# Two FFNs of 64 experts around an attention: experts two groups deep, and three gathers issued earlier

**Profiler page.** How to read it: one execution, slowest core, us unless ns; L and a number is a source line. 1 busy time by engine, 2 the same in 40 slices (tenths; PEclk the granted TensorE clock), 3 DMA queues, 4 the chain that set the end, 5 groups by cost and what they waited for, 6 DMA issues and landing times.

```text
span 733.6 us, 11994 instructions
## 1 busy us (share of the span) xinstructions
PE 549.1 (75%) x3762; PEld 415.4 (57%) x3797; DVE 439.4 (60%) x1387; ACT 292.1 (40%) x681; POOL 338.9 (46%) x386
## 2 busy tenths in 40 slices
PE   3655999996537989989899898999875069997100
PEld 3643999973335664756557474666543049996000
DVE  5993354534437585776868687677564036654098
ACT  3751233430225563646546464656541013443000
POOL 5105777505743506046555760423347715777500
PEclk9976699998857999999999999999995579999555
DMA  9992487633555958575766936170213357772398
GB/s 354 371 308 82 130 245 232 209 136 86 123 135 131 313 157 257 194 198 186 182 222 166 276 127 159 56 184 37 75 56 112 136 181 216 246 246 107 129 421 331
DMA packets 78522, 137.76 MB, mean 188 GB/s; under 512 B 8144, under 2 KB 63760, under 8 KB 76560
## 3 DMA queue, kind: packets, MB, share of 16 engines
q1 hardware_dynamic: 63120, 89.60, 39.5%
q0 software_dynamic: 15360, 47.65, 20.1%
HBM read 69.77 MB, written 67.45 MB: 187 GB/s over the span
## 4 chain that ended last, share of the span: by engine, by line
PE 34%; DVE 25%; POOL 19%; issue 11%; DMA 8%; ACT 3%; SPq 0%; POOLq 0%; ACTq 0%; DVEq 0%
PE bank L1687 8%; POOL xg L508 5%; POOL table L486 5%; POOL comb L522 4%; POOL ytab L549 4%; PE bank L1556 4%; PE bank L1543 4%; PE bank L1492 3%; PE bank L1475 3%; PE bank L1533 2%; DVE negmax L1109 2%; DMA comb<-yslot,slot 2%; DMA ytab<-ysb,IDX 2%; PE bank L1640 2%; PE bank L1466 2%
## 5 line engine op out<-in xcount | busy, mean ns | idle before, releaser
L749 ACT ACTIVATE Pr<-bank,negmax 128x128 f32<-128x128 f32 (+1 forms) x256 | 90.6, 422 | 155.6 <-DVE negmax L1109 155.4
L522 POOL DMA_INDIRECT comb<-yslot,slot x96 | 92.8, 967 | 51.4 <-issue 28.2
L486 POOL DMA_INDIRECT table<-xg,slot x84 | 84.2, 1002 | 47.3 <-issue 28.5
L508 POOL DMA_INDIRECT xg<-xtab,IDX x64 | 61.1, 955 | 58.3 <-DVE IDX L1006 39.1
L549 POOL DMA_INDIRECT ytab<-ysb,IDX x64 | 62.0, 968 | 39.9 <-DVE IDX L1019 21.0
L1109 DVE TENSOR_REDUCE negmax<-bank 128x2 f32<-128x512 f32 (+1 forms) x96 | 65.8, 686 | 23.9 <-PE bank L1536 16.9
L1543 PE MATMUL bank<-ident,Pr 128*128 128x128 f32 x384 | 61.0, 283 | 20.0 <-ACT Pr L749 18.6
L1492 PE MATMUL bank<-wdn,comb 128*128 (+1 forms) x256 | 63.0, 389 | 6.1 <-DVE ysb L1051 4.6
L1687 PE MATMUL bank<-mems,rest_sigma 128*128 128x512 f32 x128 | 65.0, 633 | 2.4 <-ACT V L776 2.4
L1475 PE MATMUL bank<-wup,xdT 128*128 (+1 forms) x512 | 64.3, 282 | 0.0
L1475 PEld LDWEIGHTS bank<-wup,xdT 128*128 128x128 f32 x512 | 63.5, 202 | 0.0
(11 more groups left out here) (280 smaller groups left out, 1064.6 us busy)
## 6 DMA issues: line engine op xcount, KB each, us to landing
ytab<-zrow SPq DMA_DIRECT2D x16, 768.0 KB
table<-zrow SPq DMA_DIRECT2D x8, 1316.0 KB, 12.7
xg<-table SPq DMA_DIRECT2D x16, 658.0 KB, 4.6
yslot<-ysb SPq DMA_DIRECT2D x16, 512.0 KB, 3.6
thirds<-part SPq DMA_DIRECT2D x16, 384.0 KB, 3.0
rows<-ytab SPq DMA_DIRECT2D x8, 768.0 KB, 9.4
wup<-w_up SPq DMA_DIRECT2D x1, 4096.0 KB, 18.0
rows<-thirds SPq DMA_DIRECT2D x8, 384.0 KB, 4.9
```

The costliest lines, as they stand in the source:

```text
L486: g.indirect_dma_start(out=table[:, :], out_offset=bass.IndirectOffsetOnAxis(slot[:, t, k:k + 1], 0), in_=rows_, in_offset=None).then_inc( ...
L508: g.indirect_dma_start(out=xg[gi % 2][:, e, 0:C + E], out_offset=None, in_=xtab[:, :], in_offset=bass.IndirectOffsetOnAxis(IDX[:, n:n + 1] ...
L522: g.indirect_dma_start(out=comb[:, t, k, :], out_offset=None, in_=yslot[:, :], in_offset=bass.IndirectOffsetOnAxis(slot[:, 2 * b + t, k:k ...
L749: last = a.activation(Pr[n % 2][:, w * i:w * i + w], bank[n % 2][:, w * i:w * i + w], ACT.Exp, bias=negmax[n % 2][:, i:i + 1])
```

**Starting point.**

| | before |
|---|---|
| median of three runs | 735.21 us |
| profiled execution: own time / its span | 735.79 / 733.6 us |
| mean granted TensorE clock | 0.873 |
| busy, share of the span: TensorE, VectorE, ScalarE, GpSimd | 75%, 60%, 40%, 46% |
| chain that ended last: TensorE, VectorE, GpSimd, DMA | 34%, 25%, 19%, 8% |
| first FFN's gathers (L508): first to last start | 60.3 to 139.8 us |
| second FFN's scatters (L549): busy, mean of one | 62.0 us, 968 ns |

**Task.**

```python
x = x + 0.5 * ffn(layernorm(x))
x = x + attention(layernorm(x))        # causal, 16 heads, plus a gated read of 4 memories
x = x + 0.5 * ffn(layernorm(x))

# ffn, on N = 2048 tokens
scores = sigmoid(x @ w_gate)                       # 64 experts
_, topk_idx = top_k(scores, 6)                     # w: the 6 scores over their sum
x_disp = zeros(64, 128, 256).at[expert, place].set(x_rows)   # at most 128 tokens an expert
g_r, v_r = split(x_disp @ w_up)                    # 256 -> 2 x 32
out_r = (silu(g_r) * v_r) @ w_down                 # 32 -> 256
out = shared_mlp(x) + sum over k of w[k] * out_r[expert_k, place_k]
```

**Modification.** Each engine's order of the steps is changed alike: step g now has the row transposes of group g+2 and the up product of g+1, and two groups instead of three are under way ahead of the first step. The number of buffers stays. Three of the six gathers of `combine(1, 0)` are issued before the power of batch 0, the other three behind it.

```diff
+        EARLY_ROWS = 3
...
-            def combine(b, t):
+            def combine(b, t, k0=0, k1=TOPK):
                 if b > 0:
                     pool.wait_ge(combined, 2 * (b - 1) + t + 1)
-                for k in range(TOPK):
+                for k in range(k0, k1):
...
             def attention_():
                 combine(0, 0)
                 combine(0, 1)
+                combine(1, 0, 0, EARLY_ROWS)
                 reciprocal_deviations2(0)
                 number_pair(0)
-                combine(1, 0)
+                combine(1, 0, EARLY_ROWS)
...
# TensorE (ScalarE and VectorE alike)
                 def estep(i, u, rows_=True, ups=True):
                     if rows_:
-                        turn_rows(i + 1 + u, 1 - u)
+                        turn_rows(i + 1, u)
                     turn_hidden(i, u)
                     if ups:
-                        up(i + 1, u)
+                        up(i + u, 1 - u)
                     down(i, u)
...
                 turn_rows(0, 0)
                 turn_rows(0, 1)
                 up(0, 0)
-                turn_rows(1, 0)
-                up(0, 1)
                 estep(0, 0)
-                with pe.Fori(0, NG // 2 - 2) as i:
+                estep(0, 1)
+                with pe.Fori(1, NG // 2 - 1) as i:
+                    estep(i, 0)
                     estep(i, 1)
-                    estep(i + 1, 0)
-                estep(NG // 2 - 2, 1, rows_=False)
-                estep(NG // 2 - 1, 0, rows_=False, ups=False)
+                estep(NG // 2 - 1, 0, rows_=False)
                 estep(NG // 2 - 1, 1, rows_=False, ups=False)
```

More of the change, by code:

```diff
@@ L718, in estep @@
                     if rows_:
-                        copy_xd(i + 1 + u, 1 - u)
+                        copy_xd(i + 1, u)
                     copy_hT(i, u)
                     if ups:
-                        tanh_up(i + 1, u)
+                        tanh_up(i + u, 1 - u)
                     copy_y(i, u)
@@ L727, in moe @@
                 tanh_up(0, 0)
-                copy_xd(1, 0)
-                tanh_up(0, 1)
                 estep(0, 0)
                 estep(0, 1)
-                estep(1, 0)
-                with act.Fori(1, NG // 2 - 2) as i:
+                with act.Fori(1, NG // 2 - 1) as i:
+                    estep(i, 0)
                     estep(i, 1)
-                    estep(i + 1, 0)
-                estep(NG // 2 - 2, 1, rows_=False)
-                estep(NG // 2 - 1, 0, rows_=False, ups=False)
+                estep(NG // 2 - 1, 0, rows_=False)
                 estep(NG // 2 - 1, 1, rows_=False, ups=False)
@@ L1054, in estep @@
                     if rows_:
-                        copy_xd(i + 1 + u, 1 - u)
+                        copy_xd(i + 1, u)
                     if ups:
-                        hidden(i + 1, u)
+                        hidden(i + u, 1 - u)
                     copy_y(i, u)
@@ L1062, in moe @@
                 hidden(0, 0)
-                copy_xd(1, 0)
-                hidden(0, 1)
                 estep(0, 0)
                 estep(0, 1)
-                estep(1, 0)
-                with own.loop(1, NG // 2 - 2, 14 if f else 8) as i:
+                with own.loop(1, NG // 2 - 1, 14 if f else 8) as i:
+                    estep(i, 0)
                     estep(i, 1)
-                    estep(i + 1, 0)
-                estep(NG // 2 - 2, 1, rows_=False)
-                estep(NG // 2 - 1, 0, rows_=False, ups=False)
+                estep(NG // 2 - 1, 0, rows_=False)
                 estep(NG // 2 - 1, 1, rows_=False, ups=False)
```

**Outcome.** Change in run time: -0.72%.

| | before | changed |
|---|---|---|
| median of seven runs | 735.21 us (733.36 to 735.73) | 729.96 us (725.44 to 732.89) |
| ratio, 95% interval | | 0.9928 (0.9904 to 0.9952) |
| profiled execution: own time / its span | 735.79 / 733.6 us | 732.89 / 730.4 us |
| mean granted TensorE clock | 0.873 | 0.883 |

The kernel became 5.25 us faster by the medians; the interval reaches from 3.5 to 7.1 us. The profiled execution is the slowest of the seven of the changed kernel, so its trace isn't the typical one: its span is only 3.2 us shorter than that of the kernel before.

A forecast was written before the change was run, and what follows sets the result against it. GpSimd was taken to set the pace, by row gathers in the first FFN and scatters in the second. 735.2 - 0.9 (first FFN) - 0.3 (early gathers) - 2.65 (second FFN) = 731.4 us, between 728.5 and 734.2.

The forecast's parts named there:

- Second FFN: Start of the second FFN: first down product and first scatter no longer stand behind other work, 2.65 us, reaching the end.
- First FFN: First FFN: 3.2 us won behind the last gather, less GpSimd's 2.3 us late start; 0.9 us left.
- one less exposed turn-and-down pass: First FFN, behind the last group's row transposes: three turn-and-down passes are left instead of four, worth 3.2 us.
- the subtraction: First FFN's start: group 3's transposes at 87.9 us instead of 84.8, so GpSimd starts 2.3 us late to its last gather.
- The early gathers: Ahead of the first batch's power: three gathers fit GpSimd's 5.65 us idle time; 0.3 us for a little less traffic.
- The other side: Late clock frees first-FFN buffers 5 us late, K stack slows, scatters leave no slack: about 737 us; slower, chance 0.07.

**Why the prediction was right, and where it was not.**

The forecast was 731.4 us (728.5 to 734.2), 3.8 us less than before; 729.96 us was measured, 5.25 us less. The main cause of the gain is the shallower pipeline: less work stands ahead of the first results in the second FFN, and less behind the last rows in the first. The first FFN's order alone took the kernel from 734.71 to 731.2 us, the second's alone to 732.18 us, the three early gathers alone to 733.74 us. The three add up to 7.0 us, the whole gives 5.25 us; the intervals of the parts (2.1 to 4.6, 1.1 to 3.2 and 0.1 to 1.8 us) leave room for that.

**Second FFN, forecast 2.65 us: held.** The forecast said that the first down product, and with it GpSimd's first result scatter, no longer stands behind the transposes of group 3 and the up product of group 2, 0.9 and 1.75 us of issue. (The rows that it names show durations of 1.04 and 1.90 us; the two shorter figures are in the chain of work in the trace before, as 0.87 and 1.73 us.) With the second FFN's order alone the first scatter came 12.73 us after the first row transposes; with three groups deep and those transposes at the same clock it was 15.3 to 15.4 us. The 64 scatters took 80.18 us as against 80.20, so the gain arrived at the end. In the changed kernel's own trace 1.90 us are seen, since its first transposes ran at the lower clock, 1.88 us instead of 1.06. With dummy products in the first FFN they ran at the upper clock in the changed order too, and the first scatter came after 11.85 us: 2.76 us less than the 14.61 of the kernel before.

**First FFN, forecast 0.9 us: the term that was mis-sized.** The forecast took 3.2 us for one less exposed turn-and-down pass behind the last rows, and subtracted 2.3 us because the row buffers come free later at the start. Both mechanisms are real. The first had its size: from the last row gather to the first gather of token results it was 24.35 us before and 21.14 us in the changed kernel. The second, 2.3 us, came out so in one trace and was nothing in another. In the changed kernel's trace the gather that begins group 5 waited 2.69 us for group 3's transposes, the last gather came 81.80 us after the first instead of 79.45, and 0.86 us of gain were left. But the forecast took the lower clock during the whole first pass (hidden transposes, up and down product of group 0) as given. With the first FFN's order alone the clock stood at 1.00 from 82 us on and not from 88, the last gather came after 79.43 us, and the whole 3.14 us from the first row gather to the first gather of token results were won. With dummy products that hold the clock at 1.00 the last gather came after 79.64 us, and the same stage took 100.73 us against 103.64 us for the old order with the same products. So the subtraction belongs only to executions in which the clock rises late; the forecast made it a certainty. How many of the changed kernel's executions these are stays open, as each kernel left one trace. The times don't tell: the seven executions spread over 7.5 us (725.44 to 732.89), three times what the late clock costs, and the kernel with the first FFN's order alone had the early clock in an execution that was also its slowest (733.24 of 730.83 to 733.24 us).

**The early gathers, forecast 0.3 us: the direction held, the size is open.** They filled GpSimd's wait, 5.65 us ahead of the power, of which 1.92 us was left in the changed kernel. Alone they brought 0.1 to 1.8 us. The first scores, as forecast, didn't come sooner by them: 26.71 us after the first power, and 26.42 and 26.84 us in two kernels without them. The 1.62 us by which the stretch from first power to first scores was shorter in the changed kernel's trace go mostly with the clock, which the forecast didn't count there: the k product took 1.99 us and in the kernel before 3.78 us; it took 1.99 us as well in the kernel that changed the second FFN alone, and there the stretch took 26.42 us instead of 27.85 without any early gather.

**The other side, forecast about 737 us.** None of it occurred. It wanted the clock to rise later than in the kernel before; in the changed kernel's trace it rose as late, not later (25.7 us after the first row gather, 25.8 before), and the last gather lost 2.35 us against the 2.3 that the forecast had already subtracted, not 5. The scores didn't come later behind the early gathers (26.2 to 26.7 us after the power with them, 26.4 to 26.8 without them at the same clock), and the result scatters stayed back to back, 80.28 us from first to last.

**What of it was luck.** That the total lies well inside the range is in part luck: the parts don't make it up as forecast. Alone they gave 3.5, 2.5 and 1.0 us where 0.9, 2.65 and 0.3 were said. The whole (5.25 us) came out nearer to the forecast (3.8) than the sum of the parts (7.0); the intervals allow it, and no run gives a reason.

The Trainium skill, "TensorE: Matmul & The Clock Gate", Part 1, states that the number of slow matmuls at a start differs from run to run of one kernel. No kernel here left two traces, but two kernels with the same order in the first FFN agree with it: group 0's down product took 3.10 us in one and 1.95 us in the other. The same part treats the ramp as under 1% of a typical kernel's span; 2.3 us of 730 us is 0.3%, and it still took most of the 3.2 us that the first FFN's order had to give.

**What to carry to other kernels.**

In a loop whose pace another engine sets, work done ahead on the engine that doesn't set it can cost at either end: it leaves more to do behind the last input, and it delays the first result. Here GpSimd set the pace. One group less ahead won 3.1 us behind the last input where GpSimd feeds the loop, and 2.6 us ahead of the first result where GpSimd takes what the loop gives; in between, GpSimd's pace stayed at 1.25 us a gather and 80.2 us for the scatters. Before moving the reader of a buffer, list everything that releases it: row transposes moved ahead of a down product tied the release to a second engine's copy, and the kernel took 747.49 us against 734.71 before. Where a wait has about a microsecond of slack, cost the work ahead of it at both clock levels, and give the forecast both cases.

**What the runs showed of the hardware.**

The rise of TensorE's granted clock early in the first FFN wasn't at one place. Counted from the first row gather, up to which these kernels run the same program, the clock reached 1.00 about 26 us later in two executions (before and changed), and about 20 us later in four others (each part alone, and the kernel with the row transposes moved). In all six it had been at its lower level since 74 us at the latest, and TensorE was busy without a gap from 76 us until it rose. The order of the experts doesn't sort them: before and the early gathers alone share one order, the changed kernel and the first FFN alone the other. With the clock up, as with the dummy products in the changed kernel, group 0's pass of hidden transposes, up product and down product is issued in 4.1 us (78.58 to 82.67); in the changed kernel's own trace it took 7.2 us (81.18 to 88.33).
